# Norm statistics taken where the tiles are finished, double norms in one pass, expert bias in the accumulation

### What does this kernel compute?

```python
h = _L0_tok_ref(x, ...)
h = jnp.concatenate([cls, h], axis=1)
h = h + _L0_attn_ref(_layernorm(h, axis=-1), ...)   # bilinear scan
h = h + _L0_ffn_ref(_layernorm(h, axis=-1), ...)    # 8 experts, best one, + onehot @ b2
h = h + _L1_attn_ref(_layernorm(h, axis=-1), ...)
h = h + _L1_ffn_ref(_layernorm(h, axis=-1), ...)    # starts with a second layernorm, 12 heads, then experts
h = h + _L2_attn_ref(_layernorm(h, axis=-1), ...)   # 12 heads
h = h + _L2_ffn_ref(_layernorm(h, axis=-1), ...)
h = h + _L3_attn_ref(_layernorm(h, axis=-1), ...)   # starts with a second, root-mean-square norm
h = h + _L3_ffn_ref(_layernorm(h, axis=-1), ...)
```

### What was edited?

The statistics buffer `bn` becomes permanent. The code that finishes a tile takes its statistics: in the embedding, in `add_back`, in the layer-0 expert loop, in the layer-1 mixer, in `heads_attention`, and in `experts` after the sums are read back, now in four transfers. `normalise` begins with the aggregation. The two pairs of norms become one call with `again`: the second root is worked out from the first variance, VectorE scales once with the product, and GpSimd writes the once-normalised tiles to `x` beside it. The addition of `x` to `h` after the layer-1 attention moves from a block of its own to GpSimd inside the attention loop. The layer-0 expert bias was an `add_back`; now it is a fifth matmul of each tile's accumulation, from a copy of the gates that ScalarE makes once per chunk.

```diff
+        self.bn = sb("bn", [TILE, TILES, 6])
...
                         nc.vector.scalar_tensor_tensor(t.h[:, n, :], t.h[:, n, :], var[:, 1, n:n + 1],
-                                                       rows[:, 1, :], ALU.mult, ALU.add)
+                                                       rows[:, 1, :], ALU.mult, ALU.add).then_inc(h_done, 1)
+                    for n in range(DEPTH * g, DEPTH * (g + 1)):
+                        dve.wait_ge(h_done, n + 1)
+                        nc.vector.bn_stats(t.bn[:, n, :], t.h[:, n, :])
...
-def normalise(t, src, eps, *, keep=None, centred=True, gain=None, bias=None, feature_major=True, wide=False):
+def normalise(t, src, eps, *, keep=None, centred=True, again=None, gain=None, bias=None, wide=False):
...
-                with dve.Fori(0, TILES // 4) as i:
-                    for u in range(4):
-                        nc.vector.bn_stats(bn[:, bass.ds(4 * i + u, 1), :],
-                                           src[:, bass.ds(4 * i + u, 1), :]).then_inc(bn_done, 1)
-                dve.wait_ge(bn_done, TILES)
                 for i in range(TILES):
-                    nc.vector.bn_aggr(mv[:, i, :], bn[:, i, :]).then_inc(mv_done, 1)
+                    nc.vector.bn_aggr(mv[:, i, :], t.bn[:, i, :]).then_inc(mv_done, 1)
                 dve.wait_ge(mv_done, TILES)
-                mean, var = mv[:, :, 0], mv[:, :, 1]
                 if not centred:
-                    one(nc.vector.tensor_tensor(sd[:, 2, :], mean, mean, ALU.mult))
-                    one(nc.vector.tensor_tensor(sd[:, 3, :], sd[:, 2, :], var, ALU.add))
-                    var = sd[:, 3, :]
-                nc.vector.tensor_scalar(sd[:, 0, :], var, eps, None, ALU.add).then_inc(var_done, 1)
+                    one(nc.vector.tensor_tensor(sd[:, 1, 0, :], mean, mean, ALU.mult))
+                    one(nc.vector.tensor_tensor(var, sd[:, 1, 0, :], var, ALU.add))
+                if again is None:
+                    nc.vector.tensor_scalar(whole[:, 0, :], var, eps, None, ALU.add).then_inc(var_done, 1)
+                else:
+                    one(nc.vector.tensor_scalar(whole[:, 0, :], var, eps, None, ALU.add))
+                    nc.vector.scalar_tensor_tensor(whole[:, 1, :], whole[:, 0, :], again, var, ALU.mult, ALU.add).then_inc(var_done, 1)
+                    nc.vector.tensor_scalar(mean, mean, -1.0, None, ALU.mult).then_inc(mv_done, 1)
+                    dve.wait_ge(mv_done, TILES + 1)
                 dve.wait_ge(root_done, 1)
-                one(nc.vector.reciprocal(sd[:, 2, :], sd[:, 1, :]))
+                nc.vector.reciprocal(sd[:, 2], sd[:, 1]).then_inc(inv_done, 1)
+                dve.wait_ge(inv_done, 1)
                 with dve.Fori(0, TILES // DEPTH) as i:
                     for u in range(DEPTH):
-                        if feature_major:
-                            dve.wait_ge(turned, DEPTH * i + u + 1)
-                        if keep is not None:
+                        dve.wait_ge(turned, DEPTH * i + u + 1)
+                        if keep is not None and again is None:
                             dve.wait_ge(kept, DEPTH * i + u + 1)
                         at = bass.ds(DEPTH * i + u, 1)
+                        shift = ALU.subtract if again is None else ALU.add
                         if wide:
-                            nc.vector.tensor_scalar(xs[:, u:u + 1, DIM:LINE], src[:, at, 128:DIM], mv[:, at, 0:1], sd[:, 2, at],
-                                                    ALU.subtract, ALU.mult)
+                            nc.vector.tensor_scalar(xs[:, u:u + 1, DIM:LINE], src[:, at, 128:DIM], mv[:, at, 0:1], last_root[:, at],
+                                                    shift, ALU.mult)
                         if centred:
-                            nc.vector.tensor_scalar(xs[:, u:u + 1, 0:DIM], src[:, at, :], mv[:, at, 0:1], sd[:, 2, at],
-                                                    ALU.subtract, ALU.mult).then_inc(scaled, 1)
+                            nc.vector.tensor_scalar(xs[:, u:u + 1, 0:DIM], src[:, at, :], mv[:, at, 0:1], last_root[:, at],
+                                                    shift, ALU.mult).then_inc(scaled, 1)
                         else:
-                            nc.vector.tensor_scalar(xs[:, u:u + 1, :], src[:, at, :], sd[:, 2, at], None,
+                            nc.vector.tensor_scalar(xs[:, u:u + 1, :], src[:, at, :], last_root[:, at], None,
                                                     ALU.mult).then_inc(scaled, 1)
 
             @block.gpsimd
             def _(pool):
-                if keep is not None:
+                if keep is not None and again is None:
                     pool.sem_inc(kept, DEPTH)
                     with pool.Fori(0, TILES // DEPTH) as i:
                         for u in range(DEPTH):
                             pool.wait_ge(scaled, DEPTH * i + u + 1)
                             pool.sem_inc(t.passed, 1)
                             nc.gpsimd.tensor_copy(keep[:, bass.ds(DEPTH * i + u, 1), :], xs[:, u:u + 1, :]).then_inc(kept, 1)
+                elif keep is not None:
+                    pool.wait_ge(inv_done, 1)
+                    for i in range(TILES):
+                        nc.gpsimd.tensor_scalar(keep[:, i, :], src[:, i, :], mv[:, i, 0:1], first[:, i:i + 1], ALU.add, ALU.mult)
 
...
+                nc.scalar.preload_act_table(ACT.Sqrt)
                 act.wait_ge(var_done, 1)
+                nc.scalar.activation(sd[:, 1], whole, ACT.Sqrt).then_inc(root_done, 1)
...
+                    for v in range(2 if stats else 0):
+                        dve.wait_ge(added, 2 * i + v + 3)
+                        dve.sem_inc(t.passed, 1)
+                        nc.vector.bn_stats(t.bn[:, bass.ds(2 * i + v, 1), :], dst[:, bass.ds(2 * i + v, 1), :])
...
+                    pe.wait_ge(gate_done, c + 1)
                     for j in range(4):
                         pe.wait_ge(added, 4 * c + j + 1)
                         for m in range(G):
-                            last = nc.tensor.matmul(t.bank[6 + j % 2][0:TILE, 0:DIM], picked[:, m, TILE * j:TILE * (j + 1)],
-                                                    w["L0_w2"][:, m, :], start=(m == 0), stop=(m == G - 1))
-                        last.then_inc(down, 1)
+                            nc.tensor.matmul(t.bank[6 + j % 2][0:TILE, 0:DIM], picked[:, m, TILE * j:TILE * (j + 1)],
+                                             w["L0_w2"][:, m, :], start=(m == 0), stop=False)
+                        nc.tensor.matmul(t.bank[6 + j % 2][0:TILE, 0:DIM], gate_chunk[:, TILE * j:TILE * (j + 1)],
+                                         w["L0_b2"][:, 0, :], start=False, stop=True).then_inc(down, 1)
 
...
+                    act.wait_ge(down, 4 * c + 4)
+                    act.sem_inc(t.passed, 1)
+                    nc.scalar.activation(gate_chunk[:], gate[:, 0, bass.ds(CHUNK * c, CHUNK)], ACT.Identity).then_inc(gate_done, 1)
...
+                    for j in range(4):
+                        dve.wait_ge(added, 4 * c + j + 3)
+                        dve.sem_inc(t.passed, 1)
+                        nc.vector.bn_stats(t.bn[:, bass.ds(4 * c + j, 1), :], t.h[:, bass.ds(4 * c + j, 1), :])
-        add_back(t, gate, t.h, lambda g, i: w["L0_b2"][:, g, :])
...
+                    for u in range(2):
+                        dve.wait_ge(added, n(u) + 2)
+                        dve.sem_inc(t.passed, 1)
+                        nc.vector.bn_stats(t.bn[:, bass.ds(2 * i + u, 1), :], t.h[:, bass.ds(2 * i + u, 1), :])
...
+                def carry(n):
+                    at = bass.ds(n, 1)
+                    nc.gpsimd.tensor_tensor(into[:, at, :], into[:, at, :], dst[:, at, :], ALU.add)
+
...
+                        if into is not None:
+                            pool.wait_ge(added, n)
+                            pool.sem_inc(t.passed, 1)
+                            carry(n - 1)
...
+                def statistics(n):
+                    dve.wait_ge(added, n + 1)
+                    dve.sem_inc(t.passed, 1)
+                    nc.vector.bn_stats(t.bn[:, bass.ds(n, 1), :], dst[:, bass.ds(n, 1), :])
+
...
+                    if not first:
+                        statistics(n - 1)
...
-                    sp.dma_start(dst[:], rows(t.sums[0:TOKENS])).then_inc(back_in, 16)
+                    for g in range(4):
+                        sp.dma_start(dst[:, 4 * g:4 * g + 4, :], rows(t.sums[CHUNK * g:CHUNK * (g + 1)])).then_inc(back_in[g], 16)
+                    for g in range(4):
+                        sp.wait_ge(back_in[g], 16)
...
+                if out is None:
+                    for i in range(TILES):
+                        if i % 4 == 0:
+                            dve.wait_ge(back_in[i // 4], 16)
+                        nc.vector.bn_stats(t.bn[:, i, :], dst[:, i, :])
...
-    normalise(t, t.h, 1e-5, keep=t.x, feature_major=False)
-    normalise(t, t.x, 1e-5, gain=w["L1_ln1_g"], bias=w["L1_ln1_b"])
```

(78 more changed lines are left out.)

14 lines of the change are left out of this document (8 added, 6 removed).

### What does the profiler show before the change?

The page is one execution under the profiler, slowest core; times in us unless marked ns, Lnnn a source line. Parts: engine busy times, 40 slices in busy tenths (PEclk is TensorE's granted clock), DMA queues, the critical chain, the costliest instruction groups (busy, mean ns, idle before and its releaser), DMA issues. The chain is left out here.

```text
span 2760.7 us, 45402 instructions
## 1 busy us (share of the span) xinstructions
PE 2111.9 (76%) x13260; PEld 1494.0 (54%) x13260; DVE 1301.2 (47%) x2968; ACT 895.0 (32%) x1852; POOL 729.3 (26%) x728
## 2 busy tenths in 40 slices
PE   9746777884974994977899647776579953999998
PEld 9412224573753883654467312222469843989987
DVE  4349983324554113553112679999522236222222
ACT  1247862222341332332112455554222211221111
POOL 0004540002010452000000027776023421344343
PEclk9658996785885996996899769999689965999999
DMA  7000000000003771000210000000067714777774
GB/s 210 15 0 1 0 0 1 0 0 6 1 0 87 196 205 35 1 0 0 61 58 18 0 0 1 0 0 0 23 199 217 218 30 132 214 220 223 226 202 126
DMA packets 77891, 201.83 MB, mean 73 GB/s; under 512 B 17718, under 2 KB 47289, under 8 KB 69465
## 3 DMA queue, kind: packets, MB, share of 16 engines
q1 hardware_dynamic: 52760, 169.74, 18.7%
q0 software_dynamic: 25056, 31.22, 6.9%
HBM read 179.25 MB, written 22.91 MB: 73 GB/s over the span
## 5 line engine op out<-in xcount | busy, mean ns | idle before, releaser
L1742 POOL DMA_INDIRECT sums<-yblock,put x129 | 206.0, 1597 | 422.5 <-DVE yblock L2005 316.2
L1995 DVE TENSOR_TENSOR hid<-sa,banks 128x512 f32<-128x512 f32 (+1 forms) x183 | 105.9, 579 | 353.1 <-ACT sa L1882 218.4
L1790 PE MATMUL banks<-xTblock,wt 128*128 128x256 f32 (+1 forms) x1464 | 267.9, 340 | 1.9 <-ACT xTblock L1861 1.5
L1815 PE MATMUL banks<-wt,hid 128*128 128x192 f32 x1548 | 268.5, 327 | 0.1
L1882 ACT ACTIVATE sa<-banks 128x512 f32<-128x512 f32 (+1 forms) x183 | 93.2, 509 | 488.2 <-PE banks L1801 449.0
L1815 PEld LDWEIGHTS banks<-wt,hid 128*128 128x128 f32 x1548 | 249.2, 190 | 3.8 <-DVE hid L1995 3.0
L1790 PEld LDWEIGHTS banks<-xTblock,wt 128*128 128x128 f32 x1464 | 235.4, 193 | 24.8 <-issue 1.9
L632 PE MATMUL banks<-g,consts 128*128 128x400 f32 x384 | 184.7, 571 | 60.2 <-DVE g L771 56.2
L740 POOL TENSOR_TENSOR w<-u,spreadB 128x400 f32<-128x400 f32 x192 | 192.9, 1037 | 86.9 <-ACT spreadB L711 86.9
L371 PE MATMUL banks<-consts,xs 100*96 100x100 f32 (+1 forms) x320 | 72.8, 384 | 172.4 <-DVE xs L322 132.9
L1737 POOL DMA_INDIRECT xblock<-table,take x135 | 134.5, 997 | 224.1 <-DVE put L1971 114.2
(11 more groups left out here) (397 smaller groups left out, 3767.8 us busy)
## 6 DMA issues: line engine op xcount, KB each, us to landing
wt<-L3f_packed SPq DMA_DIRECT2D x41, 1152.0 KB, 5.6
wt<-L3f_packed SPq DMA_DIRECT2D x41, 576.0 KB
wt<-L3m_packed SPq DMA_DIRECT2D x20, 1152.0 KB, 5.5
wt<-L_packed SPq DMA_DIRECT2D x20, 579.0 KB
wt<-L3m_packed SPq DMA_DIRECT2D x20, 577.0 KB
wt<-L_packed SPq DMA_DIRECT2D x20, 576.0 KB
pixels<-pixels SPq DMA_DIRECT2D x16, 375.0 KB, 4.0
wu<-L_up SPq DMA_DIRECT2D x8, 576.0 KB, 4.8
```

The costliest lines, as they stand in the source:

```text
L1742: nc.gpsimd.indirect_dma_start(t.sums, bass.IndirectOffsetOnAxis(put[:, q:q + 1], 0), y[:, b % 2, q - column_of_block[b], :], None, comput ...
L1790: nc.tensor.matmul(bank[:, n * j:n * (j + 1)], wt[:, v, cols(base, 2 * p + j)], xT[:, v, 0, 0:n], start=(j == 0), stop=False, skip_group_c ...
L1815: last = nc.tensor.matmul(bankY[s], hid[:, m, 128 * s:128 * (s + 1)], wt[:, v, DOWN_AT + DIM * m:DOWN_AT + DIM * (m + 1)], start=(m == 0 a ...
L1995: nc.vector.tensor_tensor(hid[:, 2 * p:2 * p + 2, 0:n], sa[:, (PAIRS * v + p) % 2, 0:2 * n].rearrange("p (m n) -> p m n", m=2), second[:, ...
```

### How fast was the old version?

| | |
|---|---|
| median of 3 runs | 2766.42 us (2759.37 to 2766.56) |
| span of the profiled execution | 2760.7 us |
| TensorE matmul busy | 2111.9 us, 76% |
| VectorE busy | 1301.2 us, 47% |
| ScalarE busy | 895.0 us, 32% |
| GpSimd busy | 729.3 us, 26% |
| mean granted TensorE clock | 0.843 |
| statistics of the norms, L297 | 192 operations, 36.7 us on `h` and 18.4 us on `x` |
| additions of all `add_back` blocks, L839 | 22.7 us on `h`, 5.7 us on `x` |

### What did the forecast say?

Block structure was taken as the bound: each layer waits for its norm, TensorE idle while VectorE takes statistics. Removed 98 us less 17 us given back makes 81 us, so 2685 us, 8 times in 10 between 2668 and 2706.

### Faster or slower?

New time over old: 0.9731, so faster.

The changed kernel takes 2689.29 us (median of 4 runs, 2688.25 to 2692.64), the kernel before 2766.49 us beside it: ratio 0.9731, 95% interval 0.9713 to 0.9749, so 77 us or 2.7% faster. In 5 further runs, taken with a later group, it took 2683.83 us, ratio 0.9724 (0.9701 to 0.9747), 79 us less. The forecast was 2685 us, 2668 to 2706. Two executions in the experiments were slow ones, the profiled one with idle TensorE filled (2716.8 us) and one of the four with the addition in its own block (2725.8 us), so both are read with that reserve.

The account below looks back on a forecast made before the run.

Parts of the forecast that it names:

- Statistics off the head of ten norms: Ten norms keep a pass over the tiles but lose their 16 statistics, 4.79 us each, about 49 us together.
- the last tiles of the loops: Statistics of each loop's last tiles cannot hide: 0.4 to 1.5 us ten times, 8 us given back.
- the layer-0 add-back: VectorE has about as much to do there as the loop is long, so its statistics give back 3 us.
- Two double norms in one block each: Each double norm loses a whole block of 16.0 us, 32 us for both; the longer root calculation returns about 1 us.
- The addition after the attention: The whole-array addition, 3.36 us, about 4 us with its block boundary, is removed.
- The read-back in four pieces: Where expert sums are read back, four pieces can hide three quarters of the statistics, if transfers do not take longer.
- The layer-0 bias as a fifth matmul: Bias loop of about 13.5 us removed; extra matmul per tile costs some 0.33 us on TensorE, 5 us given back.
- The forecast way to a slower kernel: All 32 attention steps stretch 1.5 us (48 us), GpSimd normalisation ends last, split read-back slower: 2776 us; slower, chance 0.02.

### Why was the prediction right?

The forecast of 2685 us lies 4 us from the 2689.3 us measured, and for the right main reason: the norms were serial heads in which TensorE waited, and what left them left the end time. The main cause of the gain is that the statistics of ten norms are taken where the tiles are finished: with them put back at the head of the norms, the kernel took 2736.8 us. That the total came so close is in part luck: two terms of the sum were wrong, each by 7 us or more, in opposite directions.

- **Statistics off the head of ten norms: forecast 49 us less 11 returned (8 for the last tiles of the loops, 3 for the layer-0 add-back), 38 us; measured 45 to 51 us.** With all statistics put back the kernel took 47.5 us more by the medians, 51 us by the ratios, and 45.1 us by the two traces. Between the kernel before and the changed one the time from the last finished tile to the aggregation fell by 47.1 us over the ten norms. So of the 49 us only about 2 came back at the ends of the loops, not 8, and the layer-0 mixer, whose add-back takes statistics now, was 3.3 us shorter where its head alone saved 4.5, about 1 us returned and not 3. Inside the attention loops nothing came back, as forecast: a step of 6.75 us was equally long with and without the statistic, which fell into a wait of VectorE for TensorE (1.02 us before, 0.76 us left).
- **Two double norms in one block each: forecast 32 us less 1; measured 28 to 31 us.** With two blocks each put back, the two stages grew by 13.7 and by 14.1 to 17.1 us, by which of two profiles of the changed kernel is taken beside it. GpSimd's 16 operations of the one-pass norm (7.9 us) ended 4.2 us ahead of ScalarE's copies, so they did not end last.
- **The addition after the attention: forecast 4 us; measured 3.5 us** in its stage, by putting the block back. The total of that run could not tell it from zero.
- **The read-back in four pieces: forecast that it would hide three quarters of the statistics if the transfers did not take longer; it did.** The first piece landed 4.2 us after the issue, where one transfer landed after 10.1 us; with one transfer the aggregation came 3.8 us later, of the 4.3 us that all its statistics take. This is part of the 45 to 51 us above, twice in the kernel.
- **The layer-0 bias as a fifth matmul: forecast 13.5 - 5 = 8.5 us; measured nothing.** This is the step that failed. The price of the extra matmul was taken as a quarter of what four took, 0.33 us. It was 0.67 us at the full clock: 1.97 us a tile with it, 1.30 without. Over the whole loop, part of which ran at the half clock, it made 12.5 us (67.7 us from the first to the last addition against 55.2), against a bias loop of 13.5 us. With the bias loop put back the kernel took 2677.8 us beside 2683.8; with the fifth matmul as the only change to the kernel before, the ratio was 0.9990 (0.9974 to 1.0005). Half of the price goes with the number of weight rows: the extra matmul used 8 rows of weights between ones of 128. On 128 rows, padded with zeros, it costs the 0.33 us that were forecast, a tile takes 1.63 us, and the kernel 2671.8 us.
- **What the sum left out: the granted clock of TensorE.** The layer-2 attention became 7.2 us longer in the first profile, though its settled step stayed at 8.0 us, because the clock stayed at 0.5 (1.2 GHz) for 53 us of it, against about 26 us before. That is not the change: a second profile of the same kernel had it at 0.5 for about 35 us, and a stage 8.4 us shorter, and in nine profiles with the same attention code the stage took 162.1 to 173.9 us. Likewise the layer-0 expert stage took 116.5 to 117.0 us at a granted clock of 0.77 in four profiles and 133.5 us at 0.67 in two others with the same code there. What sets the clock was not found: 4.8 us of delay ahead of the layer-2 attention, and 16 idle-filling matmuls ahead of it, left the kernel at 2689.0 us.

So the measured sum is 77 to 86 us by parts, against 77 and 79 us in the two comparisons. The bias term (8.5 us too much) and the statistics term (7 us or more too little) cancelled. The forecast way to a slower kernel, attention steps stretched by 1.5 us, did not occur at all; its end time of 2776 us also does not follow from its own terms, since 95 us given back on top of 2685 make 2780.

### What carries over to other kernels?

Here work at the serial head of a stage was worth its full time, and the same work inside a pipelined loop was nearly free where its engine had a wait longer than it: read the wait in a settled step first. Do not price an extra small matmul inside an accumulation of large ones as a fraction of them. Try it with the same row count, with zero rows if need be; here that turned a part worth nothing into 7 to 8 us of its stage (the medians fell by 12 us). When single stages are compared, hold the granted clock beside them, since a stage differed by 12 to 17 us between executions of the same code here.

### What did the runs show of the hardware?

- A matmul with 8 rows of weights between ones with 128 rows cost TensorE 0.34 us a tile at the full clock over one on 128 rows: 1.48 + 0.49 us against 1.30 + 0.33 us, though it streams the same 192 columns. The Trainium skill, "TensorE: Matmul & The Clock Gate", Why this matters for your kernels, gives a single matmul of 32 rows the same time as one of 128; for one of 8 rows that stands between others of 128 these traces show otherwise, 0.49 against 0.33 us.
- Four read-back transfers issued one after another (300 KB each) were complete at about the time of the single one: the last four statistics, which waited for the fourth piece, began 9.4 us after the issue, against 10.1 us for the statistics behind the single transfer.
- In the attention's first step VectorE's operation on 24 elements took 3.82 us in place of 0.18 while GpSimd ran its 6.65 us addition over the whole stream; both ended at 1091.7 us. The reduction just ahead of it took 0.55 us, as without GpSimd beside it. The Trainium skill, "GPSIMD Engine Reference", Key points, says that GpSimd shares its on-chip memory interfaces with VectorE, and that they get in each other's way at VectorE instructions in a two-port mode or with two inputs from there; this row agrees as to the contention, and in which mode the operation ran is not shown. Timeline of the kernel before:

```profile
1085.02 6.65 POOL L1331 TENSOR_TENSOR h<-h,wproj 100x3072 f32<-100x3072 f32 x1 [0.94 <-DMA wproj<-L_proj]
...
1087.89 3.82 DVE L1518 TENSOR_SCALAR norm<-norm 100x24 f32<-100x24 f32 x1
...
1100.89 0.18 DVE L1518 TENSOR_SCALAR norm<-norm 100x24 f32<-100x24 f32 x1
```
